# Row maxima in three banks per double slot, another order of the score pairs, and an earlier input load

## What was changed

Three things change in the layers, and one ahead of them.

- The maxima of a double slot: before, four products of 360 keys, two before and two after the products with v, and four reductions. After, four products of 240, 480, 480 and 240 keys into three banks, and three reductions of 480 values; the first three products stand between the first two score pairs, the last one behind the second pair. The first of them takes all three banks.
- The order: the linear bundle stands between the last two score pairs, where before it stood behind both; ScalarE's and VectorE's parts of it move with it.
- `load_input(n + 2)` is issued ahead of the stores and loads of c instead of behind them.
- In the sorting stage the kept rows of a sequence are loaded by three transfers, and the three rows that pad 717 to 720 are real tokens, so that all 720 keys can be reduced.

```diff
                 sp.wait_ge(scattered[b], 16 * XT)
                 if b:
-                    sp.wait_ge(kept_loaded, 16 * b)
-                sp.dma_start(kept_x[:, b, :], sorted_d[b * N:b * N + S].rearrange("(p t) d -> p (t d)", t=T)
+                    sp.wait_ge(kept_loaded, 48 * b)
+
+                for rows, first, count in ((slice(0, LAST), 0, LAST * T), (slice(LAST, P), LAST * T, FULL)):
+                    tiles = T if count > T else FULL
+                    sp.dma_start(kept_x[rows, b, 0:tiles * D],
+                                 sorted_d[b * N + first:b * N + first + count].rearrange("(p t) d -> p (t d)", t=tiles)
+                                 ).then_inc(kept_loaded, 16)
+                sp.dma_start(kept_x[LAST:P, b, FULL * D:T * D],
+                             sorted_d[b * N + KEEP - (T - FULL):b * N + KEEP].rearrange("(p t) d -> p (t d)", t=T - FULL)
                              ).then_inc(kept_loaded, 16)
                 if b >= 3:
...
-MAX_FROM = 53
-GROUP_SLOTS = STEP_TILES // GROUPS
-MAX_JOINED_AT = {4: 0, 28: 1, 52: 2}
+
+
+MANY = 4 * P
+MAX_FROM = 54
+GROUP_MAXIMA = STEP_TILES // 2 // GROUPS
+MAX_JOINED_AT = {5: 0, 29: 1, 53: 2}
...
-def max_slot(at):
-
-    return (at - MAX_FROM) % STEP_TILES
-
-
-def max_tile(slot):
-
-    rest = slot % GROUP_SLOTS
-    return 2 * (slot // GROUP_SLOTS) + rest // (2 * T), rest // 2 % T, rest % 2
+def max_index(at):
+
+    return (at - MAX_FROM) % STEP_TILES // 2
+
+
+def max_tile(index):
+
+    return index // T, index % T
...
                     load_qk(1)
+                if n + 2 < STEPS:
+                    for i in range(4):
+                        freed(sp, "c", n + 1, i)
+                    if n + 2 >= B:
+                        sp.wait_ge(x_stored, 16 * (n + 2 - B + 1))
+                    load_input(n + 2)
+                if n + 1 < STEPS:
                     for g in range(GROUPS):
                         sp.wait_ge(c_loaded[g], 16 * N_STACK * (n + 1))
                     store_parts(1, 3 * n + 6)
                     sp.wait_ge(parts_stored, 16 * PARTS * (3 * n + 6))
                     for g in range(GROUPS):
                         load_c(g)
-                if n + 2 < STEPS:
-                    for i in range(4):
-                        freed(sp, "c", n + 1, i)
-                    if n + 2 >= B:
-                        sp.wait_ge(x_stored, 16 * (n + 2 - B + 1))
-                    load_input(n + 2)
...
+            def max_product(n, at, lane, bank, cols, keys):
+                pair, qt = max_tile(max_index(at))
+                rows = slice(lane * LANE, lane * LANE + KQ)
+                return mm(job_ps[0:P, bank, cols], q_stack[rows, pair, qt * P:(qt + 1) * P], k_stack[rows, pair, keys])
+
             def maxima(n, at):
 
-                if max_step(n, at) == STEPS:
+                step, index = max_step(n, at), max_index(at)
+                if step == STEPS:
                     return
-                slot = max_slot(at)
-                pair, qt, half = max_tile(slot)
-                if slot % GROUP_SLOTS == 0:
-                    pe.wait_ge(qk_loaded[slot // GROUP_SLOTS], 16 * N_STACK * (max_step(n, at) + 1))
-                for i in range(2):
-                    bank = take("max", max_step(n, at), slot, i)
-                    lane = i * LANE
-                    done.add(mm(job_ps[0:P, bank, 0:HALF], q_stack[lane:lane + KQ, pair, qt * P:(qt + 1) * P],
-                                k_stack[lane:lane + KQ, pair, half * HALF:(half + 1) * HALF]))
+                if index % GROUP_MAXIMA == 0:
+                    pe.wait_ge(qk_loaded[index // GROUP_MAXIMA], 16 * N_STACK * (step + 1))
+                second, first, both = (take("max", step, index, i) for i in range(3))
+                few = S - MANY
+                max_product(n, at, 0, both, slice(0, few), slice(MANY, S)).then_inc(few_done, 1)
+                done.add(max_product(n, at, 1, second, slice(0, MANY), slice(0, MANY)))
+                done.add(max_product(n, at, 0, first, slice(0, MANY), slice(0, MANY)))
+
+            def last_maxima(n, at):
+
+                step, index = max_step(n, at), max_index(at)
+                if step == STEPS:
+                    return
+
+                pe.wait_ge(few_done, step * STEP_TILES // 2 + index + 1)
+                few = S - MANY
+                done.add(max_product(n, at, 1, bank_of(("max", step, index, 2)), slice(few, 2 * few), slice(MANY, S)))
...
             for n in range(STEPS):
                 for first in range(0, STEP_TILES, 2):
                     scores(n, first, 0)
+                    maxima(n, first)
                     scores(n, first, 1)
-                    maxima(n, first)
+                    last_maxima(n, first)
                     if n or first:
                         values(*divmod(n * STEP_TILES + first - 2, STEP_TILES))
                         values(*divmod(n * STEP_TILES + first - 1, STEP_TILES))
-                    maxima(n, first + 1)
                     scores(n, first + 1, 0)
-                    scores(n, first + 1, 1)
                     for at in (first, first + 1):
                         if at in MAX_TURNED_AT:
                             turn_max(n, MAX_TURNED_AT[at])
...
                             tail_jobs(n - 1, at)
                         if n + 1 < STEPS:
                             projection_jobs(n + 1, at)
+                    scores(n, first + 1, 1)
...
+            def exponential(n, at, pair):
+
+                tile = n * STEP_TILES + at
+                act.wait_ge(scores_ready, 2 * tile + pair + 1)
+                if pair == 0 and tile >= 3:
+
+                    act.wait_ge(pv_done, tile - 2)
+                nc.scalar.activation(prob[:, at % 3, 2 * pair:2 * pair + 2, :],
+                                     score_ps[0:P, 2 * pair:2 * pair + 2, 0:HALF], ACT.Exp,
+                                     scale=-1.0 if at < KINDS_SLOTS else DH ** -0.5).then_inc(exp_done, 1)
+
             for at in range(STEP_TILES):
                 projection(0, at)
             for n in range(STEPS):
                 for first in range(0, STEP_TILES, 2):
+                    exponential(n, first, 0)
+                    exponential(n, first, 1)
+                    if first % T == 0 and (n or first):
+                        copy_out(n * STEP_SPANS + first // T - 1)
+                    exponential(n, first + 1, 0)
                     for at in (first, first + 1):
                         if at == GELU_AT and n:
                             gelu(n - 1)
-                        tile = n * STEP_TILES + at
-                        for pair in range(2):
-                            act.wait_ge(scores_ready, 2 * tile + pair + 1)
-                            if pair == 0 and tile >= 3:
-
-                                act.wait_ge(pv_done, tile - 2)
-                            nc.scalar.activation(prob[:, at % 3, 2 * pair:2 * pair + 2, :],
-                                                 score_ps[0:P, 2 * pair:2 * pair + 2, 0:HALF], ACT.Exp,
-                                                 scale=-1.0 if at < KINDS_SLOTS else DH ** -0.5).then_inc(exp_done, 1)
-                        if at == first and at % T == 0 and tile:
-                            copy_out(tile // T - 1)
-                    for at in (first, first + 1):
                         if n:
                             tail(n - 1, at)
                         if n + 1 < STEPS:
                             projection(n + 1, at)
+                    exponential(n, first + 1, 1)
...
-                slot = max_slot(at)
-                pair, qt, half = max_tile(slot)
-                for lane in range(2):
-                    bank = full(dve, "max", max_step(n, at), slot, lane)
-                    g, col = pair // 2, qt * GH + lane * GH // 2 + pair % 2
-                    keys = job_ps[0:P, bank, 0:HALF].rearrange("p (t k) -> p t k", t=3)[:, :, 0:P if half == 0 else LAST]
-                    nc.vector.tensor_reduce(neg_max[:, g, half, col:col + 1], keys, AX.XY, ALU.max,
-                                            negate=True).then_inc(bank_free[bank], 1)
+                index = max_index(at)
+                pair, qt = max_tile(index)
+
+                g, cols = pair // 2, [qt * GH + lane * GH // 2 + pair % 2 for lane in range(2)]
+                for i, to in enumerate((neg_max[:, g, 0, cols[1]:cols[1] + 1], neg_max[:, g, 0, cols[0]:cols[0] + 1])):
+                    bank = full(dve, "max", max_step(n, at), index, i)
+                    nc.vector.tensor_reduce(to, job_ps[0:P, bank, 0:MANY], AX.X, ALU.max, negate=True
+                                            ).then_inc(bank_free[bank], 1)
+                bank = full(dve, "max", max_step(n, at), index, 2)
+                nc.vector.tensor_reduce(neg_max[:, g, 1, cols[0]:cols[1] + 1:GH // 2],
+                                        job_ps[0:P, bank, 0:2 * (S - MANY)].rearrange("p (h k) -> p h k", h=2), AX.X, ALU.max,
```

(35 more changed lines are left out.)

## The program it belongs to

```python
_, idx = jax.lax.top_k(scores, k)                      # k = 717
...
for i in range(L):                                     # 4 layers
    q, k, v, c = (heads(x @ W[i] + b[i]) ...)
    denom = cn * jnp.swapaxes(cn, -1, -2)              # cn: norms of the rows of c
    s1 = 1.0 - jnp.einsum('bhld,bhrd->bhlr', c, c) / denom + eye
    p1 = jax.nn.softmax(s1, axis=-1)
    s2 = jnp.einsum('bhld,bhrd->bhlr', q, k) * scale
    p2 = jax.nn.softmax(s2, axis=-1)
    ctx = jnp.einsum('bhlr,bhrd->bhld', 0.5 * p1 + 0.5 * p2, v)
    attn_out = layer_norm(ctx @ Wo[i] + bo[i] + x, g1[i], b1[i])
    h = jax.nn.gelu(attn_out @ Wi[i] + bi[i], approximate=False)
    x = layer_norm(h @ Wo2[i] + bo2[i] + attn_out, g2[i], b2[i])
```

## Baseline

| | before |
|---|---|
| median of three | 7073.68 us (7071.46 to 7089.87) |
| profiled execution: time, span | 7095.06 us, 7093.3 us |
| mean granted TensorE clock | 0.937 |
| TensorE matmul busy | 5777.9 us (81%) |
| VectorE busy | 3976.1 us (56%) |
| ScalarE busy | 3915.4 us (55%) |
| GpSimd busy | 2072.5 us (29%) |

### One profiled run, no edit

The page is one execution under the profiler, slowest core; times in us unless marked ns, Lnnn a source line. Parts: engine busy times, 40 slices in busy tenths (PEclk is TensorE's granted clock), DMA queues, the critical chain, the costliest instruction groups (busy, mean ns, idle before and its releaser), DMA issues. The chain is left out here.

```text
span 7093.3 us, 117505 instructions
## 1 busy us (share of the span) xinstructions
PE 5777.9 (81%) x44861; PEld 3241.2 (46%) x44861; DVE 3976.1 (56%) x9254; ACT 3915.4 (55%) x5640; POOL 2072.5 (29%) x1606
## 2 busy tenths in 40 slices
PE   0378888888888888888888889888888888988699
PEld 0234444444444454444444445444444444544466
DVE  7455655555555565555555556555555555655244
ACT  0166666666666666666566666666666666666110
POOL 3213323233322332323332333232333233322200
PEclk9899999999999999999999999999999999999776
DMA  3533222333343322333343332232343333222101
GB/s 115 117 68 61 50 50 54 61 67 75 67 76 61 65 46 48 62 68 67 67 81 62 61 58 49 50 72 61 67 82 66 62 61 58 48 50 46 33 28 31
DMA packets 277549, 438.16 MB, mean 62 GB/s; under 512 B 125725, under 2 KB 150245, under 8 KB 276885
## 3 DMA queue, kind: packets, MB, share of 16 engines
q1 hardware_dynamic: 273941, 424.61, 29.8%
q0 software_dynamic: 3072, 6.30, 0.3%
HBM read 289.49 MB, written 139.02 MB: 60 GB/s over the span
## 5 line engine op out<-in xcount | busy, mean ns | idle before, releaser
L965 ACT ACTIVATE la_prob<-la_score 120x720 f32<-120x720 f32 x4608 | 3254.8, 771 | 1447.1 <-PE la_score L680 1432.8
L1088 DVE TENSOR_REDUCE la_neg_max<-la_job 120x1 f32<-120x360 f32 (+1 forms) x4608 | 2236.3, 524 | 1272.3 <-PE la_job L680 1253.0
L680 PE MATMUL la_out<-la_prob,la_v_aug 120*32 120x360 f32 (+1 forms) x18432 | 1694.1, 486 | 0.6 <-ACT la_prob L965 0.6
L680 PE MATMUL la_job<-la_k_stack,la_q_stack 48*120 48x360 f32 x4608 | 1131.6, 396 | 133.2 <-DVE la_hid L1021 41.3
L680 PEld LDWEIGHTS la_job<-la_k_stack,la_q_stack 48*120 48x120 f32 x4608 | 544.7, 182 | 997.2 <-issue 696.0
L680 PE MATMUL la_score<-la_q_stack,la_k_stack 50*120 50x360 f32 x4608 | 731.2, 369 | 183.7 <-ACT la_prob L965 183.5
L680 PE MATMUL la_score<-la_c_stack,la_d_stack 48*120 48x360 f32 x4608 | 747.2, 384 | 79.1 <-ACT la_prob L965 76.5
L680 PEld LDWEIGHTS la_out<-la_prob,la_v_aug 120*32 120x32 f32 (+1 forms) x18432 | 490.6, 111 | 663.5 <-issue 525.8
L1274 POOL TENSOR_TENSOR la_part<-la_opT,la_part 96x1440 fp32r<-96x1440 f32 x96 | 313.1, 3261 | 1131.6 <-DVE la_part L1030 1131.6
L680 PEld LDWEIGHTS la_score<-la_q_stack,la_k_stack 50*120 50x120 f32 x4608 | 406.7, 180 | 399.2 <-ACT la_prob L965 339.0
L680 PEld LDWEIGHTS la_score<-la_c_stack,la_d_stack 48*120 48x120 f32 x4608 | 442.9, 185 | 210.8 <-ACT la_prob L965 132.4
(11 more groups left out here) (171 smaller groups left out, 5871.4 us busy)
## 6 DMA issues: line engine op xcount, KB each, us to landing
parts_scratch<-la_part SPq DMA_DIRECT2D x192, 540.0 KB, 4.8
la_q_stack<-parts_scratch SPq DMA_DIRECT2D x576, 90.0 KB, 3.2
la_k_stack<-parts_scratch SPq DMA_DIRECT2D x576, 90.0 KB, 4.0
la_c_stack<-parts_scratch SPq DMA_DIRECT2D x576, 90.0 KB, 4.6
la_d_stack<-parts_scratch SPq DMA_DIRECT2D x576, 90.0 KB, 5.4
la_c_tok<-state_scratch SPq DMA_DIRECT2D x64, 270.0 KB, 8.4
la_resid<-state_scratch SPq DMA_DIRECT2D x32, 540.0 KB, 10.7
state_scratch<-la_x SPq DMA_DIRECT2D x32, 540.0 KB, 7.0
```

Of the source, the lines that this page charges most:

```text
L680: return nc.tensor.matmul(out, a, b, start=start, stop=stop)
L965: nc.scalar.activation(prob[:, at % 3, 2 * pair:2 * pair + 2, :], score_ps[0:P, 2 * pair:2 * pair + 2, 0:HALF], ACT.Exp, scale=-1.0 if at ...
L1088: nc.vector.tensor_reduce(neg_max[:, g, half, col:col + 1], keys, AX.XY, ALU.max, negate=True).then_inc(bank_free[bank], 1)
```

## Forecast, written ahead of the run

The prediction took TensorE to set the pace in most double slots. Of 440 us from the stop, 120 us came back, leaving 320; 320 - 120 + 80 - 10 = 270 us less, 6805 us, range 6630 to 6970.

## On the chip

The edit saved 1.2% of the run time.

The changed kernel takes 6995.64 us (median of four, 6987.06 to 7011.48) against 7078.85 us for the kernel before in the same comparison. The ratio is 0.9884 with a 95% interval of 0.9861 to 0.9907: faster by 1.2%, or 83 us, less than a third of the 270 us forecast, and outside the range. The profiled execution took 7011.48 us with a span of 7009.1 us and a mean granted clock of 0.949.

A forecast was written before the change was run, and what follows sets the result against it.

The forecast's parts named there:

- The stop goes: At each step's end, loading the next input ahead of the c stores removes TensorE's stop: 440 us at most over 30 steps.
- The c stacks come late: At the next step's start, the early load shares DMA with the c stores: about 4 us late, 120 us given back.
- The bundle's place: Behind projection or MLP bundles, the next double slot's second pair waits for an exponential: 0.2 us in 19 slots, 120 us.
- The three banks: In the maxima, three reductions in place of four spare VectorE time mostly not on the path; no term in the sum.
- Fewer waits for exponentials where there is no bundle: In double slots without a bundle, the spread score pairs take 80 us off 210.5 us of waits for exponentials.

## Afterwards

### Why the prediction was right in direction and wrong in size

The main cause of the measured gain is the earlier input load. Before, TensorE stood still for 11.7 us at each step's start, waiting for an input whose load was queued behind the loads of the c stacks. With that load moved alone the kernel took 6709.0 us, 376 us less than before. The rest of the change gave back 287 us of this, so about 83 us were left.

The step of the forecast that failed is the one that put the maxima in three banks at nothing ("three reductions in place of four spare VectorE time that is mostly not on the path"). With the early load and the three banks, and the bundle where it was before, the kernel took 6900.4 us, 191 us more than with the early load alone. The terms one by one:

- **The stop goes (forecast: 440 us).** Right as a mechanism, and somewhat large: with the load alone each step became 12.6 us shorter (197.38 to 184.79 us), where 14.7 us were forecast, and the kernel 376 us. It was read from the wait, from the order of the queue, and from the low clock behind the stop. The Trainium skill, "DMA: Bandwidth & Descriptors", section "Anatomy of one DMA — SWDGE (gpsimd) path", says that the DMA engines do not wait on semaphores and that any such wait happens on the issuing sequencer before dispatch. By that, a load is as late as whatever stands ahead of it on its queue; the sync queue's trace agrees, with the load issued right behind the last c load, 18 us after the first.
- **The c stacks come late (forecast: 4 us per step, 120 us, by contention with the stores).** The size was near, and the reason was half of it. In the changed kernel TensorE waited for the c stacks 87.2 us, 3.2 us per step. With the load moved alone the stores took 2.5 us longer, as forecast, but TensorE waited only 8.5 us in nearly the same stretch of the layers. With the rest of the change and the load late it waited 0.8 us, and with everything but the bundle's new place 17.4 us. Both are needed: the early load ahead of the stores, and the queue's trigger, the last score pair of slot 59, which the new order puts behind a 2.2 us bundle.
- **The bundle's place (forecast: 0.2 us in 19 double slots, 120 us, for exponentials).** In the changed kernel it costs 95 us (6995.6 against 6900.4 us with the bundle put back behind both pairs). With the bundle put back the MLP slots and those of q, k and the hidden layer became 2.7 us shorter per step, 83 us over 31 steps, so there the term was near; the slots with and behind turned maxima became 2.9 us longer, which cancels it. What is left is the step's boundary: slot 70 fell from 6.24 to 4.07 us and slot 0 from 6.16 to 4.93 us, 3.4 us per step or 105 us over 31 steps, and that is the wait for the c stacks (87.2 us in the changed kernel, 17.4 us with the bundle put back) with the low clock behind it. The forecast counted it as a cost of the early load alone and did not ask which other queue waits for the score pair that the bundle delays. The wait for exponentials alone can be large: with the old maxima and the bundle between the pairs the kernel took 7364.8 us, 656 us more than with the input load alone, and TensorE stood 0.7 us behind each MLP bundle and 1 us behind those of q, k and the hidden layer.
- **The three banks (forecast: nothing on the path).** This is the step that failed. The forecast counted the reductions' time and not the banks. The first product waits until VectorE has emptied every shared bank, right behind the bundle that filled them, and a score pair and the products with v stand behind it. With the bundle behind both pairs that is 0.45 us in an MLP slot, 0.8 to 1.4 us where the maxima are turned, and 0.9 to 2.1 us in the slots behind those. Nearly all of the last is the low clock: an estimate from those slots' lengths and granted clocks gives 3.9 of 4.2 us per step. With the four products moved behind the products with v, the turned slots 30 and 54 took their old length of 4.2 us again, which shows the place of the claim as their cost; but bundles then waited for reductions, slots elsewhere ran at a low clock, and the kernel took 6981.0 us. With the banks claimed one at a time it took 6890.3 us. Neither brought the time back. The 191 us are what is left after a gain of 3.5 us per step, 110 us, in the slots with hardly a bundle. Not all of them is shown to be the banks: the two profiled executions are 216 us apart, of which the steps make 157 us, 5.1 us each, and the last stage 52 us, with the same code at a lower clock. (That kernel also has the three loads per sequence of the sorting stage, which ends within 1 us of the same time in both.)
- **Fewer waits for exponentials where there is no bundle (forecast: 80 us, by the spread of the pairs).** Right in size: the double slots with hardly a bundle take 3.0 us less per step, 94 us in all. It comes with the products for the maxima that stand between the first two pairs, not with the bundle's place: these slots take 34.8 us per step in the changed kernel, 34.4 us with the bundle behind both pairs, but 38.3 us with the bundle between the pairs and the old maxima.
- **The last stage.** Not forecast. In the profiled executions it took 415 us before, 440 us after and 395 us with the input load alone, at granted clocks of 0.69, 0.65 and 0.74. Its code is the same in all three. There is one such trace of each kernel, and executions of one kernel differ by as much: the one with the three banks and the bundle behind both pairs took 6859.8 to 6915.9 us, at mean clocks of 0.952 to 0.943. Whether the change costs anything here is therefore not shown.

The sum by the profiled executions of the changed kernel and of the one with the load alone, which are 311 us apart: 4.2 us per step lost at the step's boundary, 3.9 in the MLP slots and 4.8 in and behind the turned slots; 1.1 us won back in the slots of q, k and the hidden layer and 3.1 us in those with hardly a bundle. That is 8.6 us per step, 266 us over 31 steps; the other 45 us are the last stage.

### What to carry to other kernels

Before an operation is moved past a long bundle, list everyone who waits for it, the DMA queue too: here the stores and loads behind the last score pair came 2 us later, and with the early input load ahead of them that cost 3.4 us per step. An operation that claims all banks of a shared ring stops its engine until the slowest reader has emptied the last one: here VectorE's part of a turned bundle stopped TensorE for 1.60 us. Look for a place where the banks have long been read, and count what stands behind it in order. Measure the parts of a bundled change apart: one moved load was worth 5.2%, and with the rest of the change only 1.2% was left.

### What the runs showed of the hardware

- The low clock also came behind short waits. Behind the 4.23 us wait for the c stacks the granted clock was 0.50. The Trainium skill, "TensorE: Matmul & The Clock Gate", section "HAM oscillation — how this bites in real kernels", tells of a kernel that waits for a DMA in every tile and starts each tile at the low clock; the wait for the c stacks is such a case, and the trace agrees. With the three banks and the bundle behind both pairs, a wait of 1.60 us for turned maxima was followed by sixteen products with v in 2.63 us in place of 1.42, and that slot ran at 0.77.
- The length of the wait does not tell whether the clock falls. In the changed kernel the same wait is 1.43 us, and the products behind it keep their speed; in the row of that slot the clock is 1.00:

```profile
3359.07 0.56 PE L690 MATMUL la_job<-la_k_stack,la_q_stack 48*120 48x240 f32 x3 [1.43 <-DVE la_maxT L1141]
...
3359.76 1.42 PE L690 MATMUL la_out<-la_prob,la_v_aug 120*32 120x360 f32 x16
```

```profile
3359.76:3365.29 5.53, 5.12 (x46) 2.92 (x44) 4.20 (x9) 2.84 (x4) 0.00 (x0) 1.00 0.02 4
```

- With the banks claimed one at a time the wait for turned maxima is 0.5 us at most, and the slot runs at 0.77 again. What decides it was not tried and stays open.
- The last stage's clock was between 0.63 and 0.74 in the four profiled executions read for it, though its instructions are the same. It was lowest with the three banks and the bundle behind both pairs (447 us at 0.63), in the slowest of that kernel's four executions. What sets it was not tried and stays open.
